# Memory mixer: squares summed on GpSimd, 64x64 readout tails with one eviction, other PSUM banks, root chain redone

**Profile.** How to read it: one execution, slowest core, us unless ns; L and a number is a source line. 1 busy time by engine, 2 the same in 40 slices (tenths; PEclk the granted TensorE clock), 3 DMA queues, 4 the chain that set the end, 5 groups by cost and what they waited for, 6 DMA issues and landing times. The chain is left out here.

```text
span 498.5 us, 8707 instructions; the slowest of 8 cores (490.4 to 498.5 us)
## 1 busy us (share of the span) xinstructions
PE 448.4 (90%) x3187; PEld 346.2 (69%) x3187; DVE 281.8 (57%) x680; ACT 255.7 (51%) x527; POOL 159.1 (32%) x135
## 2 busy tenths in 40 slices
PE   5806999999999999999898899999889888999993
PEld 4804678667777777777665567769867776788882
DVE  4187473375555555555488788949428435444442
ACT  4462353544344344344486868775154447566661
POOL 3000475000653545599127000030009110344520
PEclk9855997899999999999999999979999889999998
DMA  7902980005599996600300000000196000456400
GB/s 192 239 24 83 235 206 1 1 1 137 150 326 274 324 288 180 175 1 1 129 0 1 0 2 0 2 0 1 31 251 148 1 9 1 112 149 181 116 1 23
DMA packets 27142, 49.81 MB, mean 100 GB/s; under 512 B 4091, under 2 KB 20068, under 8 KB 26236
## 3 DMA queue, kind: packets, MB, share of 16 engines
q1 hardware_dynamic: 27100, 49.26, 36.2%
HBM read 48.92 MB, written 0.29 MB: 99 GB/s over the span
## 5 line engine op out<-in xcount | busy, mean ns | idle before, releaser
L1112 DVE TENSOR_TENSOR ex_lo<-PS,ex_hi 128x372 bf16<-128x372 f32 x108 | 58.9, 545 | 70.7 <-ACT ex_hi L1075 70.2
L761 POOL TENSOR_TENSOR ex_ul<-ex_f 128x1536 bf16<-128x1536 f32 (+1 forms) x18 | 39.2, 2179 | 151.6 <-DMA ex_fd<-ex_down_dram 151.6
L1031 PE MATMUL PS<-ex_fd,ex_hi 128*124 128x192 bf16 x324 | 80.6, 249 | 2.5 <-DVE ex_lo L1112 2.5
L1033 PE MATMUL PS<-ex_fd,ex_lo 128*124 128x192 bf16 x324 | 80.0, 247 | 0.0
L1032 PE MATMUL PS<-ex_dl,ex_hi 128*124 128x192 bf16 x324 | 78.9, 244 | 0.0
L1075 ACT ACTIVATE ex_hi<-PS 128x372 bf16<-128x372 f32 x108 | 51.9, 481 | 38.6 <-DVE PS L1098 37.1
L1010 PE MATMUL PS<-ex_xh,ex_f 128*128 128x372 bf16 x168 | 53.6, 319 | 1.7 <-DVE ex_lo L1112 1.2
L1014 PE MATMUL PS<-ex_xr,ex_rl 128*128 128x372 bf16 x168 | 53.9, 321 | 0.0
L1013 PE MATMUL PS<-ex_xr,ex_f 128*128 128x372 bf16 x168 | 53.9, 321 | 0.0
L1012 PE MATMUL PS<-ex_xh,ex_ul 128*128 128x372 bf16 x168 | 53.8, 320 | 0.0
L1011 PE MATMUL PS<-ex_xl,ex_f 128*128 128x372 bf16 x168 | 53.7, 320 | 0.0
(11 more groups left out here) (300 smaller groups left out, 857.1 us busy)
## 6 DMA issues: line engine op xcount, KB each, us to landing
ex_f<-ex_up_dram SPq DMA_DIRECT2D x28, 384.0 KB, 8.7
ex_fd<-ex_down_dram SPq DMA_DIRECT2D x18, 576.0 KB, 10.1
ex_f<-ex_up_dram SPq DMA_DIRECT2D x10, 768.0 KB, 7.0
ex_f<-ex_up_dram SPq DMA_DIRECT2D x16, 192.0 KB, 5.2
mm_wr<-mm_wr_dram SPq DMA_DIRECT2D x1, 2304.0 KB, 15.4
mm_wi<-mm_wi_dram SPq DMA_DIRECT2D x2, 1024.0 KB, 12.5
at_w<-at_w_dram SPq DMA_DIRECT2D x4, 480.0 KB, 7.1
tok<-txt_dram SPq DMA_DIRECT2D x2, 924.0 KB, 12.8
```

The source lines that it names most:

```text
L761: po.tensor_tensor(self.ul[:, h, :], self.f0[:, h, :], self.high(self.f0, h, every), ALU.subtract)
L1031: pe.matmul(y, hi[:, c % NB, t], dh, start=(c == 0 and j != 1), stop=False)
L1033: ins = pe.matmul(y, lo[:, c % NB, t], dh, start=False, stop=(c == IC - 1 and j != 0))
L1112: v.tensor_tensor(lo[:, c % NB, :], up_bank(n), hi[:, c % NB, :], ALU.subtract).then_inc(lo_ready, 1)
```

**Starting point.**

| what | before |
|---|---|
| time, median of 3 runs | 503.51 us (502.79 to 577.85) |
| the profiled execution's own time | 500.26 us |
| span of its slowest core (core 2) | 498.5 us |
| spans of the 8 cores | 490.4 to 498.5 us |
| PE / DVE / ACT / POOL busy | 448.4 / 281.8 / 255.7 / 159.1 us |
| granted TensorE clock, core 2 | 0.94 of full |

**Task.**

```python
def _gated_rmsnorm(x, gate, w, eps=1e-06):
    h = x * jax.nn.silu(gate)
    return h * jax.lax.rsqrt(jnp.mean(h * h, axis=-1, keepdims=True) + eps) * w
# K = 12 heads, H = 64, DIM_EXPAND = 192
z = jax.nn.silu(_causal_dw_conv(x @ W_in, conv_w))
...
stack = jnp.concatenate([p_w, re.reshape(B, L, flat), im.reshape(B, L, flat)], axis=-1)
cs = jnp.cumsum(stack, axis=1)
...
out_n = _gated_rmsnorm(out_flat, x @ W_gate, gated_norm_weight)
y_raw = jnp.einsum('blkf,kfn->blkn', out_n.reshape(B, L, K, 2 * H), W_readout)
y_val, y_gate = jnp.split(y_raw, 2, axis=-1)
y = (y_val * jax.nn.sigmoid(y_gate)).reshape(B, L, K * DIM_EXPAND)
return y @ W_out
```

**Change tried.**

- The squares of a chunk are no longer summed over partitions by TensorE chunk by chunk. GpSimd adds them up in one tile `ss` (`sum_squares`) for the first five chunks; TensorE takes `ss` and the last chunk's squares together, ahead of the last chunk's readout. Half of the last chunk's squares are made on VectorE.
- The root reads its sum from PSUM directly (no reduction on VectorE), and its tables are loaded at other places. `spread_scale` stands ahead of `readout(5, 1)` instead of behind it. `keep_busy` goes from 24 to 8 fillers.
- The third readout tile is made by 64x64 matmuls, eight instead of four, so that values of both heads lie in one bank and gates in the other. One copy of 128x744 takes them out, instead of four of 64x372. The special order of the readout weights and their half-wise scaling go away.
- The last convolution goes to bank 4 instead of bank 6 and stands ahead of the first spreads. The gates use other banks, and gate 4 moves behind the spreads.
- VectorE's scaling and values are split so that the first part of a chunk does not stand behind `kept` of the third tile.

```diff
-                po.tensor_scalar(w[:, 0:128], w[:, 0:128], weight, 0.5, ALU.mult, ALU.mult)
-                po.tensor_scalar(w[:, 128:256], w[:, 128:256], weight, None, ALU.mult)
-                for i in range(2):
-                    at = slice(256 + 64 * i, 320 + 64 * i)
-                    po.tensor_scalar(w[:, at], w[:, at], weight, self.half[:, i:i + 1], ALU.mult, ALU.mult)
+                po.tensor_scalar(w[:, 0:EX], w[:, 0:EX], weight, 0.5, ALU.mult, ALU.mult)
+                po.tensor_scalar(w[:, EX:2 * EX], w[:, EX:2 * EX], weight, None, ALU.mult)
...
-        CB = (0, 1, 6, 7, 0, 1, 6, 7, 0, 1, 6, 7, 6)
+        CB = (0, 1, 6, 7, 0, 1, 6, 7, 0, 1, 6, 7, 4)
...
-        GB = (4, 5, 4, 5, 4, 0, 1, 5, 4, 6, 7, 6)
+        CBGATE = 3
+        GB = (4, 5, 4, 5, 0, 1, 6, 7, 4, 5, 6, 7)
...
+        GBTAKEN = (0, 0, 0, 0, 9, 10, 11, 12, 13, 0, 0, 0)
...
                     after(pe, "z_taken", CBPREV[PLACE[m]] + 1)
+                    if PLACE[m] == NZ - 1:
+                        pe.wait_ge(s["g_ready"], CBGATE)
...
                     after(pe, "g_ready", GBPREV[g] + 1)
-                    if GB[g] in CB:
-                        pe.wait_ge(s["z_taken"], max(i for i in range(NZ) if CB[i] == GB[g]) + 1)
+                    after(pe, "z_taken", GBTAKEN[g])
...
-                def squares(c):
-
-                    if c == 0:
-                        pe.wait_ge(s["g_ready"], 2 * NKC)
-                    pe.wait_ge(s["sq_ready"], 2 * c + 2)
+                def early_squares():
+
+                    pe.wait_ge(s["g_ready"], 2 * NKC)
+                    pe.wait_ge(s["ss_ready"], 2 * LAST - 1)
                     for j in range(NTILE):
-                        for i in range(2):
-                            ins = pe.matmul(squares_out(c, j), sq[:, c % 2, i, j * TP:(j + 1) * TP], mean[:, :],
-                                            start=(i == 0), stop=(i == 1))
+                        pe.matmul(squares_out(j), ss[:, j * TP:(j + 1) * TP], mean[:, :], start=(j == 0), stop=False)
+
+                def last_squares():
+
+                    for i in range(2):
+                        pe.wait_ge(s["sq_ready" if i == 0 else "sq_v"], 2 * LAST + 1 if i == 0 else 1)
+                        for j in range(NTILE):
+                            ins = pe.matmul(squares_out(j), sq[:, LAST % 2, i, j * TP:(j + 1) * TP], mean[:, :],
+                                            start=False, stop=(i == 1 and j == NTILE - 1))
                     ins.then_inc(s["ssq_mm"], 1)
...
+                    if q == 2:
+
+                        for half in range(2):
+                            at = slice(half * EX + 128, half * EX + EX)
+                            for part in range(2):
+                                for i in range(2):
+                                    rows = slice(64 * i, 64 * i + 64)
+                                    ins = pe.matmul(k.PS[rows, RO[n % 2] + half, 0:GT], wr[rows, c, part, at],
+                                                    f[rows, c % 3, part, :], start=(part == 0), stop=(part == 1))
+                                    if half == 1 and part == 1:
+                                        ins.then_inc(s["ro_mm"], 1)
+                        return
...
                 gate(3)
-                gate(4)
                 conv(9)
                 conv(10)
                 conv(11)
+                conv(12)
                 spread(0, 0)
                 spread(0, 1)
-                conv(12)
+                gate(4)
                 gate(5)
...
+                    if c == LAST:
+                        early_squares()
+                        last_squares()
                     readout(c, 0)
                     if c == LAST:
-                        squares(c)
+                        spread_scale()
                     readout(c, 1)
-                    if c == LAST:
-                        spread_scale()
                     readout(c, 2)
                     if c + 2 < NKC:
                         spread(c + 2, 1)
-                    if c < LAST:
-                        squares(c)
-                k.keep_busy(pe, 24)
+                k.keep_busy(pe, 8)
...
-                    keep_half(c, 0)
+                    act.activation(dr[:, c, :, :], read_out(n), ACT.Copy).then_inc(s["kept"], 1)
                     if c + 2 < NKC:
                         magnitude(c + 2)
-                    keep_half(c, 1).then_inc(s["kept"], 1)
...
                     if c == LAST:
-                        act.preload_act_table(ACT.Sqrt)
+                        act.wait_ge(s["ssq_mm"], 1)
+                        act.activation(rt[0:TP, :], k.PS[0:TP, SS, 400:400 + NTILE], ACT.Sqrt, bias=k.eps6[0:TP, :]).then_inc(s["rt_ready"], 1)
+                        act.preload_act_table(ACT.Tanh)
                     keep(c, 0)
...
-                    if c == LAST:
-                        act.wait_ge(s["ms_ready"], 1)
-                        act.activation(rt[0:TP, :], ms[0:TP, :], ACT.Sqrt, bias=k.eps6[0:TP, :]).then_inc(s["rt_ready"], 1)
-                        act.preload_act_table(ACT.Tanh)
                     if c + 2 < NKC:
                         trig(c + 2)
+                    if c + 2 == LAST:
+                        act.preload_act_table(ACT.Sqrt)
...
-                def scaled(c):
+                def scaled_gate(c):
                     if c == 0:
                         v.wait_ge(s["rsb_mm"], 1)
+                    v.wait_ge(s["kept"], 3 * c + 2)
+                    rb = k.PS[:, RB, 0:GT].unsqueeze(1).to_broadcast([128, 2, GT])
+                    v.tensor_tensor(yg[:, c, :, :], yg[:, c, :, :], rb, ALU.mult).then_inc(s["gs_ready"], 1)
+
+                def scaled_rest(c):
                     v.wait_ge(s["kept"], 3 * c + 3)
...
+                def square():
+
+                    v.wait_ge(s["h_ready"], NKC)
+                    after(v, "ss_ready", 2 * (LAST - 2) + 1)
+                    v.tensor_tensor(sq[:, LAST % 2, 1, :], f[:, LAST % 3, 1, :], f[:, LAST % 3, 1, :], ALU.mult).then_inc(s["sq_v"], 1)
...
-                v.wait_ge(s["ssq_mm"], NKC)
-                v.tensor_reduce(ms[0:TP, :], k.PS[0:TP, SS, 400:400 + NKC * NTILE].rearrange("p (c j) -> p j c", j=NTILE),
-                                X, ALU.add).then_inc(s["ms_ready"], 1)
+                square()
...
+                def sum_squares(c):
+
+                    if c == 0:
+                        po.wait_ge(s["sq_ready"], 2)
+                        po.tensor_tensor(ss[:, :], sq[:, 0, 0, :], sq[:, 0, 1, :], ALU.add).then_inc(s["ss_ready"], 1)
+                        return
+                    for i in range(2):
+                        po.wait_ge(s["sq_ready"], 2 * c + i + 1)
+                        po.wait_ge(s["ss_ready"], 2 * c - 1 + i)
+                        po.tensor_tensor(ss[:, :], ss[:, :], sq[:, c % 2, i, :], ALU.add).then_inc(s["ss_ready"], 1)
```

More of the change, by code:

```diff
@@ L1149, in __init__ @@
         self.wr = sb("wr", [128, NKC, 2, 2 * EX])
-        self.half = sb("half", [128, 2])
         self.wo = sb("wo", [128, 3 * NKC, D])
@@ L1222, in vector @@
         v.memset(mw.mean[:, :], 1.0 / (KH * 2 * HH))
-        for i in range(2):
-            v.memset(mw.half[64 * i:64 * i + 64, i:i + 1], 0.5)
-            v.memset(mw.half[64 * i:64 * i + 64, 1 - i:2 - i], 1.0)
         v.wait_ge(s["par_a"], 5)
@@ L1258, in memory_mixer @@
         zq = sb("zq", NQC, 2, GT)
-        r = sb("r", NKC, GT)
-        dd = sb("dd", NKC, GT)
+        dr = sb("dr", NKC, 2, GT)
+        dd, r = dr[:, :, 0, :], dr[:, :, 1, :]
         f = sb("f", 3, 2, GT)
@@ L1266, in memory_mixer @@
         sq = sb("sq", 2, 2, GT)
+        ss = sb("ss", GT)
         z0, st, sa, pw, pd, iv = (sb(n, L) for n in ("z0", "st", "sa", "pw", "pd", "iv"))
         wk = sb("wk", 2, L)
-        ms, rt, rs = (sb(n, NTILE) for n in ("ms", "rt", "rs"))
+        rt, rs = (sb(n, NTILE) for n in ("rt", "rs"))
         yr, gr = dd, r
@@ L1275, in memory_mixer @@
                  "late_ready", "w_mm", "rt_mm", "trig_ready", "zw_ready", "aw_ready", "rot_ready", "run_v", "prod_ready", "f_ready",
-                 "g_mm", "g_ready", "h_ready", "sq_ready", "ssq_mm", "ms_ready", "rt_ready", "rs_ready", "rsb_mm", "ro_mm", "kept",
+                 "g_mm", "g_ready", "h_ready", "sq_ready", "sq_v", "ss_ready", "ssq_mm", "rt_ready", "rs_ready", "rsb_mm", "ro_mm", "kept",
                  "gs_ready", "th_ready", "y_ready", "wo_mm")
@@ L1298, in zdst, with squares_out @@
             return zq[:, (m - 1 - NKC) // 2, 1 - (m - 1 - NKC) % 2, :]
-        def squares_out(c, j):
-            return k.PS[0:TP, SS, 400 + c * NTILE + j:401 + c * NTILE + j]
+        def squares_out(j):
+            return k.PS[0:TP, SS, 400 + j:401 + j]
         def read_out(n):
@@ L1378, in readout @@
                         pe.wait_ge(s["z_taken"], NZ)
-                        pe.wait_ge(s["g_ready"], (7, 9)[n])
+                        pe.wait_ge(s["g_ready"], (6, 10)[n])
                     if q == 0:
```

(34 more changed lines are left out.)

**Estimate beforehand.** Only the mixer changes; VectorE keeps about 7.2 us a chunk, and TensorE sets the pace from the output product. 2.5 + 2 + 2 = 6.5, less about 1: 5.5 us off, 503.5 to 498.0 (494.0 to 502.0, eight in ten).

**Outcome.** The kernel needs nearly the same time, 0.38% less.

The changed kernel took 500.61 us (median of 20 runs) beside 503.3 us for the kernel before on the same chip (20 runs). The ratio is 0.9962, 95% interval 0.9944 to 0.998: a gain of 1.9 us, between 1.0 and 2.8. The forecast was a gain of 5.5 us. The profiled execution took 501.64 us, its slowest core (core 0) spanned 499.9 us.

A forecast was written before the change was run, and what follows sets the result against it.

The forecast's parts named there:

- The front, 2.5 and 2 us: Mixer's start: convolution in bank 4 starts VectorE's first rotation about 2.5 us sooner; earlier last gate frees some 2 us more.
- In the six chunks little changes: Mixer's six chunks: doubled third tile adds 1.3 us, squares leaving TensorE return 1.39; VectorE's period stays near 7.2 us.
- the other side of its forecast: Six chunks: longer third tile delays the magnitude, 1.3 us each at lowered clock; 7.8 less 6.5 gained gives about 505.
- waits only 0.35 us: Six chunks: VectorE's wait in a chunk, given with the claim that its period stays near 7.2 us.
- GpSimd's sums are off the path: Six chunks: GpSimd's additions of the squares were claimed to be off the path; no size given.
- The tail, 2 us earlier: Mixer's end: earlier scale spread and 16 fewer fillers start the output product about 2 us earlier; doubled tile takes some back.
- The allowance for the clock, 1 us: Whole sum: about 1 us deducted for lower clock or the doubled tile where TensorE bounds.
- What follows starts when it ends: After the mixer: the change acts only in the mixer, about 110 of 498.5 us, and the rest starts at its end.

**Why the prediction was wrong.**

The forecast was 5.5 us off; 1.9 were measured (interval 1.0 to 2.8). All of the gain had to come from the memory mixer, and from its first convolution to its first output product the mean of the 8 cores fell only from 88.40 to 87.55 us, by 0.85. The main cause is that the change, beyond its new PSUM banks, costs the mixer 4.0 us: with the new banks and order of the last convolution and the gates alone the output product begins at 83.55 us. Half of the 4.0 is lost in the six chunks, where the doubled third readout tile holds VectorE up, and half in the tail (from the last gated chunk to the output product), where TensorE's clock falls behind a wait of 1.7 us. Point by point:

**The front, 2.5 and 2 us: the first right, the second too large.** VectorE's first rotation came 2.7 us sooner, and its wait for ScalarE fell from 2.60 to 0.65 us. The earlier gates were to free 2 us more for the third rotation; only 0.7 came, 3.4 us in all. In seven of eight cores the granted clock fell behind a wait of 2.4 us between the gates, and the third rotation came at 47.6 us; in the one where it stayed full, at 46.2, which is the 4.5 us forecast. This is a comparison of cores of one execution; no run filled that wait.

**"In the six chunks little changes": wrong.** The step added up TensorE's busy time: a third tile longer by 1.3 us against squares of 1.39 us. That sum is right, as TensorE's list grew only from 7.20 to 7.30 us a chunk. What it left out is the place. The squares stood behind the readout. The third tile stands ahead of the magnitude, an operation of ScalarE that VectorE's rotation (its first instruction on a chunk) waits for, and which before could start when half the tile was copied: from a chunk's first readout matmul to the end of that magnitude it took 5.5 us before and 6.7 after. With the new banks alone the fourth, fifth and sixth rotation began 0.84, 0.40 and 0.10 us behind the end of their magnitude (core 4), where 0.10 is the least there is; in the change the fourth and fifth began 0.10 us behind it (core 0), and the sixth 0.45, for a reason that the rows do not show. So the later magnitude took what slack there was, and VectorE, which needs 6.77 us for a chunk, was held to TensorE's 7.30. From the third to the sixth rotation the mixer took 22.28 us, against 20.42 with the new banks alone.

The prediction named this way for the other side of its forecast, with 1.3 us in each chunk; it cost 1.86 us from the third to the sixth rotation, mostly by using up the slack once. Its evidence for slack was misread: VectorE "waits only 0.35 us", but a rotation that waits at all for the magnitude has none. The row came from one of three cores whose clock was 0.92 there; in the five at full clock the fourth and fifth rotation waited for nothing. That the tile costs the time is shown: without GpSimd's additions, putting it back took the stretch from 22.19 to 20.68 us. That it acts through the magnitude is read from the rows; a kernel with the magnitude ahead of the copy was not run, and the tile's matmuls and its copy were put back together.

**"GpSimd's sums are off the path": wrong, but hidden.** GpSimd's additions slow VectorE's products, from 0.91 to 1.03 us in the changed kernel and up to 1.7 where the third tile was put back. This is a second bound just below the first. With the additions left out the stretch from third to sixth rotation fell from 22.28 to 22.19 us, with the third tile put back to 21.81, with both to 20.68. Whoever had tried only one of them would have acquitted it.

**The tail, 2 us earlier: wrong in sign.** From the last gated chunk to the output product it took 10.09 us before and 11.28 after. The step counted the 16 fillers (matmuls whose results nobody uses) that leave and the tile that grows, and not that the squares, now ahead of the first readout, leave TensorE with nothing to do for 1.7 us. In all eight cores the granted clock then fell to its lower level (1.2 of 2.4 GHz), and the readout tile took 2.0 to 2.85 us instead of 1.52. With 14 fillers in that wait the clock stayed full in all cores and the tail took 9.29 us: the clock cost 1.99 us, all of what the tail lost against the new banks alone. At full clock the reordered tail is exactly as long as that of the kernel with the new banks alone, 9.29 us, so the redone root chain gave nothing on balance: the 16 fillers that went (1.7 us) were spent on the doubled tile (1.2) and the wait for the squares (0.5). The row the forecast started from, the output product at 337.19 us, was also that of a core whose tail ran at a clock of 0.72, as two of eight did; the other six had less to give.

**The allowance for the clock, 1 us: too small and in the wrong place.** It was a lump sum, for the clock and the doubled tile together. The clock took 1.99 us in the tail alone.

**"What follows starts when it ends": only in part.** The time of the kernel did not follow the mixer. The new banks alone put the output product 4.85 us earlier, and the kernel gained 2.1 us (0.6 to 3.5), which can't be told apart from the whole change's 1.9; the mean of the eight cores' spans did fall, from 495.6 to 492.5 us, and was 495.2 in the change's own comparison. With the 14 fillers it was 495.0 (4 runs): the 1.78 us gained at the output product are not seen at the end. One reason is in the traces. Behind the mixer the next layer's first product waits for its weights, whose transfer is issued only then. From the last output product to that product it took 9.83 us in the change (mean of 8 cores), 10.61 with the new banks alone and 10.71 with the fillers, and never less than 9.24. The row of core 4 with the fillers:

```profile
362.69 0.86 PE L624 MATMUL PS<-x,at_w 128*128 128x372 f32 x2 [2.46 <-DMA at_p<-at_proj_dram]
```

That is 0.8 to 0.9 us of the gain. With the fillers the part behind this product also took 135.2 us instead of 133.4, at a granted clock of 0.941 instead of 0.948; why was not followed. In the other direction, the mean core gained 0.85 us in the mixer and the measured time 1.9 us, as the metric is the slowest core and the cores' mixers lie closer together: before, the output product came between 86.8 and 91.6 us after the first convolution, after it between 87.3 and 89.0. How much of the 1.9 us is owed to this is not shown.

The Trainium skill, "SBUF — State Buffer", section "SBUF: two separate sides", says that a VectorE instruction with two SBUF inputs and a GpSimd instruction that reads SBUF lock each other out of one pair of ports, the later one waiting for the whole of the earlier. This case's rows agree: the products, which read two SBUF tiles, took 1.70 instead of 0.93 us while GpSimd added, and were back at 0.93 with the additions left out; an addition that began 0.08 us behind a rotation took 1.68 us, one that met none 0.98 us.

**What to carry to other kernels.**

Work moved off a busy engine is not free where that engine's clock depends on being busy: look for the wait that the move leaves, read the granted clock right behind it, and if a fixed wait must stay, fill it (14 fillers gave 1.78 us at the output product). Then look whether the gain reaches the end of the kernel; here it did not show. A wait, however short, is no slack: an engine that waits 0.35 us for an operand is already held by it. When an operation grows and another of the same length leaves, ask which of the two stands ahead of what the bounding engine waits for; equal sums of busy time do not make equal periods. And when undoing one part gives nothing back, undo it together with its rival before clearing either.

**What the runs showed of the hardware.**

I had not expected a wait as short as 1.7 us to matter: TensorE had run at a granted clock of 1.00 through the chunks, waited 1.7 us, made the last squares, and was at half its clock in all eight cores. Adding 1.69 us of fillers made the same stretch 1.99 us shorter. With the last squares behind the first readout tile the wait was 1.16 us, and the clock fell in all eight cores too, one step later. Gaps of 0.6 and 0.8 us between spreads and readouts, in all eight cores of the kernel with the third tile put back, were followed by a fall in two of them and by none in six. And the cost of GpSimd's additions to VectorE depends on where they meet: 0.12 us a chunk in the changed kernel, 0.78 in a chunk of the kernel with the third tile put back, where the additions began 1.1 instead of 2.3 us ahead of the products.
